# Four programs on one core that follow each other with one meeting: semaphores cleared during the next program, raised on GpSimd alone

## The chip, the core and the metric

The kernel runs on one core of one Trainium2 chip. A core has five engines, each with its own instruction queue and sequencer: TensorE (PE; its weight loads are listed as PEld), VectorE (DVE), ScalarE (ACT), GpSimd (POOL) and SyncE (SP, which here only issues DMAs and waits). The engines are held together by semaphores. A meeting (all-engine barrier) is a point that no engine passes before all five have come to it. Time is the device time of one launch in microseconds (us).

## The reference: what is computed

Two layers act on x, 512 rows of 512 numbers, with a context of 8192 rows of 512:

```
for layer in (L0, L1):
    x = x + cross_attention(layernorm(x), ctx)   # 16 heads of 32
    x = x + self_attention(layernorm(x))
    x = x + mixture_of_experts(layernorm(x))     # 8 experts, top 2 of them per row

L0: q, k normalised per head; a padding mask drops keys at the end of ctx
    self-attention over j >= i; experts 512 -> 2048 -> 512 with silu
L1: a row mask of 512 x 8192, where 1 means -1e9
    self-attention over a window of 64 rows; experts 512 -> 1024 -> 512 with relu^2
```

All of it is float32.

## The kernel before, in words

The work is four programs that `build` (its last lines) hands one after the other to `attention`: L0x is the first cross-attention; L0a is the first self-attention, with the experts L0f behind it; L1x is the second cross-attention; L1a is the second self-attention, with the experts L1f behind it. Inside one program the engines run freely, each with its own code inside one `nc.Block`, and wait for one another through semaphores alone. L0x and L1x loop over blocks of 512 context rows: how many blocks are needed is found out on the chip (padding in L0x, the row mask in L1x), stands as an integer in the SBUF tile CTL, and each engine reads it into a register with `blocks_to_do` (L129, a TENSOR_LOAD of the sequencer) before it enters its loop (`active_loop`, L170 to L181). The loops count from 1 and not from 0 in their semaphores, since a semaphore that is waited for inside such a loop is raised once ahead of the program (`to_raise` collects these; the expert parts have some, too).

In L0x TensorE's order is: two small products for the list of active blocks (L241 to L244), the block count (L129), bias means (L731), keys of the first block (L614), query projections (L625) with the variances and spreads of the head norm (L748 to L760), and then the loop, whose first scores are at L676. Ahead of the loop TensorE waits for the scaled queries (VectorE, L1083). In L1x the order is: block count, four query projections of eight matmul pieces each (L625, 32 in all), a wait for VectorE's last read of them, the loop. GpSimd's part of L0x and L1x begins with memsets (L935 to L942) of the accumulators ACC, PB, PS and BIG.

Between two programs stand three meetings. The block ends in one (its branch is recorded at L1571). `layer_done` then lets GpSimd clear all semaphores of the program that is over (L2080: a drain of GpSimd's pipe and a clearing of a range of semaphores), and a meeting follows (L2081). The next call of `attention` raises the semaphores it needs (`raise_all`, L158, one instruction each, dealt in turn to GpSimd, SP and VectorE) if the program has any, and a third meeting follows (L159). All four programs have some, so that each has this third meeting, the first one at the very start of the kernel.

Of the kernel before, what the change touches and what calls it, by code (L numbers as in the profile page):

```python
# [18 lines left out]
DC = D // P  # L19
# [6 lines left out]
KT_ = KB // P  # L26
# [125 lines left out]
def raise_all(nc, m):  # L152

    raises, m.raises = m.raises, []
    if not raises:
        return
    for j, (sem, amount) in enumerate(raises):
        (nc.gpsimd, nc.sync, nc.vector)[j % 3].sem_inc(sem, amount)  # L158
    nc.all_engine_barrier()  # L159


def one(j):
# [264 lines left out]
def row_maxima(nc, m, L):  # L427
# [3 lines left out]
    n = L.name + "_max"  # L431
    dyn, norm = L.fixed is None, L.norm
    N = normalised_rows(nc, m, n) if dyn and not L.keys_begun else None
    U = unmasked_blocks(nc, m, n + "_blocks", m.UNMASKED[:, :, :], L.lists) if L.lists is not None else None
    S = active_blocks(nc, m, n + "_active", L.count) if L.first else None
    keys_centred = m.sem(n + "_wk_centred")
    whole = dyn and not L.row_mask
    counting = norm
    wq_loaded, wv_loaded = (m.sem(f"{n}_w{x}") for x in "qv")
    steps_done, centred = m.sem(n + "_dve"), m.sem(n + "_centred")  # L440
    biases_read, q_projected, q_read, query_ready = (m.sem(n + x) for x in ("_bmean", "_qproj", "_qread", "_qfull"))
    q_variance, q_root, q_inverse, q_spread, q_scaled = (m.sem(n + x) for x in ("_qvar", "_qroot", "_qrstd", "_qspread", "_qscaled"))
    zeroed, slots_cleared, slots_zeroed = (m.sem(n + x) for x in ("_zeroed", "_slots", "_parts_zero"))
    if not dyn:
        m.bias_loaded = m.sem(n + "_parts")

    m.fresh = []
    context_loaded, values_context = m.sem(n + "_ctx"), m.sem(n + "_ctxv")
    mask_loaded, k_projected, k_read = m.sem(n + "_mask"), m.sem(n + "_kproj"), m.sem(n + "_kread")
    v_projected, v_read = m.sem(n + "_vproj"), m.sem(n + "_vread")  # L450
    scores_ready, scores_taken, bias_ready = m.sem(n + "_scores"), m.sem(n + "_taken"), m.sem(n + "_bias")
    squared, inverse_ready, keys_final = (m.sem(n + x) for x in ("_sq", "_rstd", "_kfull"))
    maxima_done, mask_summed = m.sem(n + "_block"), m.sem(n + "_summed")
    values_stored = [m.sem(f"{n}_vstored{kb}") for kb in range(KT_)]
    keys_stored = [m.sem(f"{n}_kstored{c}") for c in range(DC)]
    count_loaded, counted = [m.sem(f"{n}_count_mask{u}") for u in range(4)], m.sem(n + "_counted")

    NS = DC * NQ
    QF = m.QF
# [48 lines left out]
    class Parts:  # L508
# [86 lines left out]
        def tensor(pe):  # L595
            if S:
                S.tensor(pe)
                pe.wait_ge(S.listed, S.listed_at)
            nb = blocks_to_do(pe, m, L)
            t = nc.tensor  # L600

            def project_keys(j, x, d):
# [115 lines left out]
            if not dyn:  # L718
                all_keys(0, [0])
                all_queries(0)  # L720
                if U:
                    U.tensor(pe)
                    pe.wait_ge(U.listed, U.listed_at)
                pe.wait_ge(wv_loaded, 16)
                scores(0, False)
                return nb

            if norm:
                pe.wait_ge(S.vectors, 16)
# [13 lines left out]
            if norm:  # L743
# [13 lines left out]
                for half in range(2):  # L757
                    for e in range(2):
                        c = 2 * half + e
# [11 lines left out]
                pe.wait_ge(q_scaled, DC)  # L771
            if not begun:
                pe.wait_ge(wv_loaded, 16)
            pe.wait_ge(q_read, DC)

            def body(i):
# [348 lines left out]
def shifts(nc, m, L, A):  # L1125


    n = L.name
    steps_done, transposed, summed, flags_written = (m.sem(n + x) for x in ("_shift_dve", "_shift_tr", "_shift_sums", "_shift_flags"))
    even_written, odd_written = m.sem(n + "_shift_even"), m.sem(n + "_shift_odd")  # L1130
    R = m.small[:, 0:64]
    parts = m.NMX.rearrange("p (a w) -> p a w", w=HD)
# [178 lines left out]
def weighted_values(nc, m, L, weights, A):  # L1311


    M = shifts(nc, m, L, A)
    slots_cleared, next_loaded = m.sem(L.name + "_slots"), m.sem(L.name + "_next")
    m.fresh = []
    n = L.name + "_pv"
    mask_loaded, scores_ready, exp_ready, product_done, sum_taken = (m.sem(n + x) for x in ("_mask", "_scores", "_exp", "_product", "_psum"))
    added_up, bias_ready, sum_zeroed = (m.sem(n + x) for x in ("_acc", "_bias", "_zeroed"))
    keys_loaded = [m.sem(f"{n}_keys{c}") for c in range(DC)]  # L1320
    steps = [(c, k) for c in range(DC) for k in range(KT_)]
    NS = len(steps)
    dyn = L.fixed is None
    kt = L.order
    whole = dyn and not L.row_mask
    NROW = 4 if whole else 3
# [230 lines left out]

    W = Chip()
    W.parts, W.slots_cleared, W.cleared = Parts, slots_cleared, L.fixed == 0
    W.denominators, W.output_ready = O.denominators_summed, O.projected  # L1560
    return W


def attention(nc, m, L, weights, then=None):
    A = row_maxima(nc, m, L)
    W = weighted_values(nc, m, L, weights, A)
    first, second, third = A.parts, W.parts, then(A, W) if then else None
    if A.first_loads:
        A.first_loads(nc.sync)
    raise_all(nc, m)  # L1570
    with nc.Block() as block:  # L1571
        @block.vector
        def _(dve):
            second.vector(dve, first.vector(dve))
            if third:
                third.vector(dve)

        @block.sync
        def _(sp):
            second.sync(sp, first.sync(sp))  # L1580
            if third:
                third.sync(sp)

        @block.tensor
        def _(pe):
            second.tensor(pe, first.tensor(pe))
            if third:
                third.tensor(pe)

        @block.scalar  # L1590
        def _(act):
            second.scalar(act, first.scalar(act))
            if third:
                third.scalar(act)

        @block.gpsimd
        def _(pool):
            second.gpsimd(pool, first.gpsimd(pool))
            if third:
                third.gpsimd(pool)  # L1600
# [461 lines left out]
def build(nc, d, out):  # L2062
    with ExitStack() as ctx:
        m = Chip()
# [3 lines left out]
        def sb(name, shape, dt=F32):  # L2068
            return ctx.enter_context(nc.sbuf_tensor(name, shape, dt))

        m.open_sems, m.fresh, m.raises = [], [], []

        def sem(name):
            m.open_sems.append(nc.alloc_semaphore(name=name))
            m.fresh.append(m.open_sems[-1])
            return m.open_sems[-1]

        def layer_done():

            nc.clear_and_free_semaphores(m.open_sems)  # L2080
            nc.all_engine_barrier()  # L2081
            m.open_sems = []

        m.sem = sem
        m.X, m.XN, m.XNT = sb("X", [P, NQ, D]), sb("XN", [P, NQ, D]), sb("XNT", [P, DC, T])
        m.BIG = sb("BIG", [P, 8 * DC * KB])
        m.KF, m.CT, m.V = sb("KF", [P, DC, KB]), sb("CT", [P, DC, KB]), sb("V", [P, KT_, D])
# [71 lines left out]
        def second_mixture(A, W):  # L2159
# [1 line left out]

        attention(nc, m, Attention("L1a", "L1a_wq", "L1a_wk", "L1a_wv", "L1a_wo", 3, fixed=1), ((m.WR, "L1f_router"),),
                  second_mixture)
        layer_done()


def laid_out(i):
# [49 lines left out]
```

## Time and profile before

| | |
|---|---|
| median of three timed runs | 1750.29 us (1749.1 to 1751.57) |
| the profiled execution: device time | 1743.46 us |
| its span, first to last instruction | 1741.7 us |
| mean granted TensorE clock in it | 0.963 of full speed (2.4 GHz) |
| TensorE busy with matmuls | 1616.5 us of 1741.7, 93% |
| VectorE, ScalarE, GpSimd busy | 1039.5, 510.9, 101.2 us |

The timed runs and the profiled execution are different executions of one program. Whatever is read from the trace is in the time of the profiled one. In it L0x runs from the start to 488 us, L0a with its experts to 982 us, L1x to 1416 us, and L1a with its experts to the end. Times in a row are us from the span's start. "PEldq", "SPq" and "POOLq" are the sequencers of TensorE, SP and GpSimd: their waits, branches, raises and register loads are not counted as busy.

### The profile page before, as it was taken

How to read it: one execution, taken by the hardware profiler on the slowest of the kernel's cores; microseconds unless marked ns; L12 is line 12 of the kernel's file. 1: busy time of each engine (PE TensorE's matmuls, PEld its weight loads, DVE VectorE, ACT ScalarE, POOL GpSimd, SP SyncE). 2: the span in 40 equal slices, each digit the busy share in tenths (PEclk: the TensorE clock that was granted, in tenths of full speed). 3: DMA queues.
4: the chain of work that ended last, by engine and by line, in shares of the span. 5: the costliest groups of instructions: out<-in, count | busy, mean ns of one | idle time of the engine just before them, and what ended most of it. 6: DMA issues, size and time to landing. Idle time of an engine off the chain costs nothing. (4 is left out here: it accounts for less than half of the span.)

```text
span 1741.7 us, 27796 instructions
## 1 busy us (share of the span) xinstructions
PE 1616.5 (93%) x9406; PEld 752.5 (43%) x9407; DVE 1039.5 (60%) x1683; ACT 510.9 (29%) x771; POOL 101.2 (6%) x82
## 2 busy tenths in 40 slices
PE   6899998999889889999999799999999889989997
PEld 2233333222233366666665333333222234467775
DVE  6577778999846551111111489988979945752223
ACT  2434424888412420010000201112758612210000
POOL 2000001000000101000000400000300000110002
PEclk9899978999989989999999899989999999989999
DMA  4333442121056867666661333230513021229996
GB/s 164 147 105 145 170 163 80 51 57 40 0 123 107 137 260 272 237 233 239 230 233 56 105 116 108 95 116 0 176 36 84 0 85 31 98 96 342 327 328 221
DMA packets 73565, 244.48 MB, mean 140 GB/s; under 512 B 7344, under 2 KB 20544, under 8 KB 53536
## 3 DMA queue, kind: packets, MB, share of 16 engines
q1 hardware_dynamic: 64896, 224.62, 39.4%
q10 hardware_dynamic: 6048, 10.69, 1.6%
q0 software_dynamic: 2560, 8.39, 1.5%
q8 instruction: 35, 0.57, 0.1%
q14 instruction: 26, 0.21, 0.0%
HBM read 218.24 MB, written 35.91 MB: 146 GB/s over the span
## 5 line engine op out<-in xcount | busy, mean ns | idle before, releaser
L1486 ACT ACTIVATE BIG<-banks 128x1024 f32<-128x1024 f32 (+5 forms) x320 | 282.2, 933 | 116.2 <-PE banks L1440 115.5
L1030 DVE CUSTOM_DVE_ANT_0 BIG<-banks,MASK,MX 128x512 bf16<-128x512 f32 (+5 forms) x384 | 229.3, 655 | 66.7 <-issue 38.2
L2007 PEld LDWEIGHTS banks<-KF,BIG 128*128 128x128 f32 x1792 | 226.9, 191 | 13.3 <-issue 13.3
L2007 PE MATMUL banks<-KF,BIG 128*128 128x160 f32 (+1 forms) x1792 | 229.0, 289 | 2.0 <-DVE KF L1734 2.0
L676 PE MATMUL banks<-KF,XN 32*128 32x512 f32 (+4 forms) x1280 | 200.0, 635 | 14.5 <-DVE MX L1030 5.4
L2035 PE MATMUL banks<-BIG,PB 128*128 128x512 f32 x448 | 202.8, 600 | 0.0
L1433 PE MATMUL banks<-XN,KF 32*128 32x512 f32 (+4 forms) x1280 | 185.9, 607 | 6.5 <-ACT BIG L1486 5.0
L1023 DVE TENSOR_REDUCE MXW<-banks 128x2 f32<-128x1024 f32 x128 | 150.3, 1216 | 52.2 <-PE banks L687 51.2
L1536 DVE TENSOR_TENSOR PB<-PB,BIG 128x2048 f32<-128x2048 f32 (+5 forms) x78 | 166.0, 2129 | 13.9 <-ACT BIG L1486 11.3
L651 PE MATMUL banks<-WV,XNT 128*128 128x512 f32 x320 | 161.7, 626 | 0.0
L1400 PE MATMUL banks<-BIG,V 128*32 128x512 f32 (+4 forms) x1280 | 157.7, 563 | 3.2 <-ACT BIG L1486 2.5
L2035 PEld LDWEIGHTS banks<-BIG,PB 128*128 128x128 f32 x448 | 81.5, 190 | 112.9 <-issue 112.9
L676 PEld LDWEIGHTS banks<-KF,XN 32*128 32x128 f32 x1280 | 62.1, 193 | 152.0 <-DVE MX L1030 70.0
L614 PE MATMUL banks<-CT,WK 128*128 128x512 f32 x224 | 113.8, 636 | 4.5 <-DVE small L417 4.5
L1433 PEld LDWEIGHTS banks<-XN,KF 32*128 32x128 f32 x1280 | 63.4, 186 | 122.0 <-issue 76.6
L1924 ACT ACTIVATE PS<-banks 128x512 f32<-128x512 f32 x20 | 11.9, 597 | 332.1 <-PE banks L2035 298.4
L1803 DVE TENSOR_TENSOR PB<-V,banks 128x640 f32<-128x640 f32 x32 | 26.3, 821 | 117.8 <-ACT V L1910 117.8
L651 PEld LDWEIGHTS banks<-WV,XNT 128*128 128x128 f32 x320 | 54.6, 191 | 92.3 <-issue 82.8
L1536 DVE TENSOR_TENSOR PS<-PS,BIG 128x2048 f32<-128x2048 f32 (+5 forms) x39 | 82.9, 2126 | 7.1 <-ACT BIG L1486 6.2
L1798 DVE TENSOR_SCALAR V<-banks 128x512 f32<-128x512 f32 x24 | 16.6, 692 | 118.2 <-PE banks L2007 117.2
L826 ACT ACTIVATE V<-banks 128x512 f32<-128x512 f32 x40 | 23.9, 597 | 209.9 <-PE banks L651 209.9
L1536 DVE TENSOR_TENSOR BIG<-BIG 128x2048 f32<-128x2048 f32 (+5 forms) x39 | 80.4, 2062 | 5.0 <-ACT BIG L1486 4.3
(284 smaller groups left out, 1418.7 us busy)
## 6 DMA issues: line engine op xcount, KB each, us to landing
BIG<-in_L0f_w SPq DMA_DIRECT2D x64, 1024.0 KB, 4.8
BIG<-in_L1f_w SPq DMA_DIRECT2D x48, 1024.0 KB, 5.2
BIG<-in_mask_q SPq DMA_DIRECT2D x16, 1024.0 KB, 9.4
CT<-in_ctx SPq DMA_DIRECT2D x9, 1024.0 KB, 4.8
XNT<-in_ctx SPq DMA_DIRECT2D x8, 1024.0 KB, 5.9
k_saved<-KF SPq DMA_DIRECT2D x32, 256.0 KB, 2.7
v_saved<-V SPq DMA_DIRECT2D x24, 256.0 KB, 2.4
KF<-k_saved SPq DMA_DIRECT2D x24, 256.0 KB, 3.4
```

The source lines that it names most:

```text
L614: last = t.matmul(bank, m.WK[:, d, x * P:(x + 1) * P], KSRC[:, d, :], start=d == 0, stop=d == DC - 1)
L651: last = t.matmul(value_bank(kb), VSRC[:, d, kb * P:(kb + 1) * P], m.WV[:, d, :], start=d == 0, stop=d == DC - 1)
L676: last = t.matmul(m.pair[(2 * at + half) % 3][:, e, k0:k1], QF[rows(g), c, q * P:(q + 1) * P], m.KF[rows(g), c, k0:k1], start=True, stop=n ...
L1023: v.tensor_reduce(m.MXW[:, H * q + h:H * q + h + 2], pair, AX.X, ALU.max).then_inc(scores_taken, 1)
L1030: last = v.tensor_tensor_reduce(m.JUNK[:, 2 * half + e, k0:k1], pair[:, e, k0:k1], bias, 1.0, mx, ALU.add, ALU.max, mx)
L1400: last = t.matmul(m.bank[6 + c % 2][rows(g), q0:q1], m.V[:, kt[k], HD * h:HD * h + HD], m.PE_[:, s % NP, g, q0:q1], start=k == 0, stop=k = ...
L1433: t.matmul(out(g), m.KF[rows(g), c, ks], m.QF[rows(g), c, q0:q1], start=not biases, stop=False)
L1486: a.activation(m.PE_[:, s % NP, 2 * half:2 * half + 2, q0:q1], m.pair[(2 * s + half) % 3][:, :, q0:q1], ACT.Exp).then_inc(exp_ready, 1)
L1536: v.tensor_tensor(dst, dst, m.PE_[:, s % NP, :, q0:q1], ALU.add).then_inc(sum_taken, 1)
L1803: v.tensor_tensor(out, ex, hidden[k % 2], ALU.mult).then_inc(hidden_copied, 1)
L2007: last = t.matmul(out, W1[k][:, d, f * P:(f + 1) * P], XE[:, d, :], start=d == 0, stop=d == DC - 1)
L2035: last = t.matmul(YB, HS[:, 4 * k + f, 0:P], W2[k][:, f, :], start=k + f == 0, stop=(k == NF - 1 and f == 3), skip_group_check=True)
```

## The change

Of the meetings between two programs only the one that ends the block is left. `layer_done` no longer clears anything; it hands the semaphores over as `left_sems`, and GpSimd clears them inside the next call of `attention`, while the other engines go on into the next program. The next program has semaphores of other numbers, so it doesn't need this to be over. GpSimd alone raises what the next program wants raised, one after the other, and no meeting follows: an engine that waits for a raised semaphore waits for the raise as well. Only the expert part needs more: a new semaphore, `counts_free`, is raised last, and each engine waits for it ahead of its expert part. At the end of the kernel what is left is cleared as before, with a meeting behind it.

TensorE reads the block count later: behind the query projections and the waits ahead of the loop. In L0x its wait for the list of active blocks moves along with it. Last, semaphores that a program doesn't use are not allocated (`m.sem(name, used)` gives None), so that there are fewer to clear and to raise: 38 raises in place of 40 at the start of L0x, and 31 in place of 40 ahead of L1x.

The diff, cut to its core (the lines left out give each `m.sem` its `used`, and put the wait for `counts_free` into ScalarE's and SP's code as into VectorE's and TensorE's):

```diff
@@ -154,9 +154,8 @@
     raises, m.raises = m.raises, []
     if not raises:
         return
-    for j, (sem, amount) in enumerate(raises):
-        (nc.gpsimd, nc.sync, nc.vector)[j % 3].sem_inc(sem, amount)
-    nc.all_engine_barrier()
+    for sem, amount in raises:
+        nc.gpsimd.sem_inc(sem, amount)
...
-    keys_centred = m.sem(n + "_wk_centred")
+    keys_centred = m.sem(n + "_wk_centred", norm)
...
@@ -595,8 +595,6 @@
         def tensor(pe):
             if S:
                 S.tensor(pe)
-                pe.wait_ge(S.listed, S.listed_at)
-            nb = blocks_to_do(pe, m, L)
             t = nc.tensor
...
@@ -723,7 +721,7 @@
                     pe.wait_ge(U.listed, U.listed_at)
                 pe.wait_ge(wv_loaded, 16)
                 scores(0, False)
-                return nb
+                return 1
...
@@ -771,6 +769,9 @@
                 pe.wait_ge(q_scaled, DC)
             if not begun:
                 pe.wait_ge(wv_loaded, 16)
+            if S:
+                pe.wait_ge(S.listed, S.listed_at)
+            nb = blocks_to_do(pe, m, L)
             pe.wait_ge(q_read, DC)
...
@@ -1564,33 +1566,43 @@
 def attention(nc, m, L, weights, then=None):
     A = row_maxima(nc, m, L)
     W = weighted_values(nc, m, L, weights, A)
+    counts_free = m.sem(L.name + "_left", then is not None)
+    if m.left_sems:
+        nc.clear_and_free_semaphores(m.left_sems)
+        m.left_sems = []
     first, second, third = A.parts, W.parts, then(A, W) if then else None
     if A.first_loads:
         A.first_loads(nc.sync)
     raise_all(nc, m)
+    if third:
+        nc.gpsimd.sem_inc(counts_free, 1)
     with nc.Block() as block:
         @block.vector
         def _(dve):
             second.vector(dve, first.vector(dve))
             if third:
+                dve.wait_ge(counts_free, 1)
...
         @block.tensor
         def _(pe):
             second.tensor(pe, first.tensor(pe))
             if third:
+                pe.wait_ge(counts_free, 1)
...
@@ -2070,18 +2082,19 @@
 
         m.open_sems, m.fresh, m.raises = [], [], []
 
-        def sem(name):
+        def sem(name, used=True):
+            if not used:
+                return None
             m.open_sems.append(nc.alloc_semaphore(name=name))
             m.fresh.append(m.open_sems[-1])
             return m.open_sems[-1]
 
         def layer_done():
 
-            nc.clear_and_free_semaphores(m.open_sems)
-            nc.all_engine_barrier()
-            m.open_sems = []
+            m.left_sems, m.open_sems = m.open_sems, []
 
         m.sem = sem
+        m.left_sems = []
...
@@ -2161,7 +2174,8 @@
 
         attention(nc, m, Attention("L1a", "L1a_wq", "L1a_wk", "L1a_wv", "L1a_wo", 3, fixed=1), ((m.WR, "L1f_router"),),
                   second_mixture)
-        layer_done()
+        nc.clear_and_free_semaphores(m.open_sems)
+        nc.all_engine_barrier()
```

How instructions move shows in their order on an engine. The first place is TensorE's code from the start of L1x, L625 being the query projections and L129 the read of the block count. Before:

```order
575 L1571 UNCONDITIONAL_BRANCH
576 L1584 UNCONDITIONAL_BRANCH
577 L129 TENSOR_LOAD CTL
578 L129 ISA x2
579 L625 MATMUL banks<-XNT,WQ 128x512 x16
580 L175 UNCONDITIONAL_BRANCH
581 L175 ISA
```

And of the change (line numbers have shifted by a few):

```order
575 L1579 UNCONDITIONAL_BRANCH
576 L1594 UNCONDITIONAL_BRANCH
577 L623 MATMUL banks<-XNT,WQ 128x512 x16
578 L129 TENSOR_LOAD CTL
579 L129 ISA x2
580 L174 UNCONDITIONAL_BRANCH
581 L174 ISA
```

The read has moved from ahead of the projections to behind them, right ahead of the loop's entry (L175, L174 of the change).

The second place is TensorE in L0x: the small products of the list (L241 to L244), the bias means (L731), and further down the last query projections, variances (L748) and spreads (L754). The start of it before:

```order
2 L241 MATMUL banks<-small,CON 16x1
3 L243 MATMUL banks<-small,CON 1x1
4 L244 MATMUL banks<-small,CON 1x16
5 L129 TENSOR_LOAD CTL
6 L129 ISA x2
7 L731 MATMUL banks<-VT,CON 128x4 x2
8 L614 MATMUL banks<-CT,WK 128x512 x12
```

The end of the part ahead of the loop, in the change:

```order
13 L623 MATMUL banks<-XNT,WQ 128x512 x8
14 L746 MATMUL banks<-BIG,CON 32x512 x2
15 L752 MATMUL banks<-BIG,CON 128x512 x4
16 L129 TENSOR_LOAD CTL
17 L129 ISA x2
18 L174 UNCONDITIONAL_BRANCH
19 L174 ISA
```

The read has gone from behind the list to the last place ahead of the loop, behind the spreads of the head norm; the order of the matmuls is the same.

The third place is GpSimd at the meeting between L0a and L1x; L2080 (L1571 of the change) is the clearing, L935 and what follows are the memsets of L1x. The raises are not in this listing. Before:

```order
27 L1571 UNCONDITIONAL_BRANCH
28 L2080 ISA
29 L1596 UNCONDITIONAL_BRANCH
30 L935 MEMSET ACC 128x2048
31 L937 MEMSET ACC 128x64
32 L941 MEMSET PB 128x2048 x2
```

And of the change:

```order
27 L1579 UNCONDITIONAL_BRANCH
28 L1571 ISA x2
29 L1608 UNCONDITIONAL_BRANCH
30 L936 MEMSET ACC 128x2048
31 L938 MEMSET ACC 128x64
32 L942 MEMSET PB 128x2048 x2
```

The clearing stands at the same place in GpSimd's queue, now as two range clears in place of one, as the numbers to be cleared lie in two pieces; the meetings around it are gone, and all raises of L1x follow it on this queue.

## Rows read from the trace of the kernel before

**Rows 1.** the page: busy us of each engine, share of the span, instructions:

```profile
PE 1616.5 (93%) x9406; PEld 752.5 (43%) x9407; DVE 1039.5 (60%) x1683; ACT 510.9 (29%) x771; POOL 101.2 (6%) x82
```

**Rows 2.** stretches: us, busy of PE, PEld, DVE, ACT, POOL, PEclk, DMA share, GB/s:

```profile
488.00:490.20 2.20, 0.00 (x0) 0.00 (x0) 0.00 (x0) 0.00 (x0) 0.00 (x0) 0.72 0.00 0
...
490.20:982.00 491.80, 466.47 (x2566) 272.95 (x2566) 146.90 (x330) 75.19 (x121) 27.01 (x22) 0.97 0.64 193
...
982.00:984.90 2.90, 0.00 (x0) 0.00 (x0) 0.00 (x0) 0.00 (x0) 0.00 (x0) 0.50 0.01 3
```

**Rows 3.** L1571 on PE's sequencer, three stretches: ns min/median/max, first and last start:

```profile
L1571 PEldq EVENT_SEMAPHORE  x1: 51/51/51, 488.0 to 488.0; - x1
...
L1571 PEldq EVENT_SEMAPHORE  x1: 51/51/51, 982.1 to 982.1; - x1
...
L1571 PEldq EVENT_SEMAPHORE  x1: 51/51/51, 1415.8 to 1415.8; - x1
```

**Rows 4.** L159 on PE's sequencer, first hand-over, columns as in 3:

```profile
L159 PEldq EVENT_SEMAPHORE  x1: 51/51/51, 490.2 to 490.2; - x1
```

**Rows 5.** timeline of PE: start, us, instruction, idle before and releaser:

```profile
10.84 1.01 PE L731 MATMUL banks<-VT,CON 128*128 128x4 f32 x4 [1.13 <-DVE CTL L233]
...
490.27 6.41 PE L614 MATMUL banks<-XNT,WK 128*128 128x512 f32 x8 [3.25 <-PEq L159]
...
985.88 16.39 PE L625 MATMUL banks<-XNT,WQ 128*128 128x512 f32 x32 [4.84 <-PEq L159]
...
1417.64 5.24 PE L614 MATMUL banks<-XNT,WK 128*128 128x512 f32 x8 [2.88 <-PEq L159]
```

**Rows 6.** read of the block count, PE's sequencer, at the start:

```profile
L129 PEldq TENSOR_LOAD <-CTL x1: 484/484/484, 9.9 to 9.9; - x1
```

**Rows 7.** entry into the loop of L0x, PE's sequencer:

```profile
L176 PEldq COMPARE_BRANCH  x1: 102/102/102, 63.4 to 63.4; - x1
```

**Rows 8.** timeline of VectorE and PE ahead of L0x's first scores:

```profile
61.85 1.28 DVE L1083 TENSOR_TENSOR XN<-XN,banks 128x512 f32<-128x512 f32 x2 [0.85 <-PE banks L754]
...
64.38 2.09 PE L676 MATMUL banks<-KF,XN 32*128 32x512 f32 x8 [2.56 <-ACT KF L819]
```

**Rows 9.** entry into the loop of L1x, PE's sequencer:

```profile
L175 PEldq MOVE  x1: 35/35/35, 1003.1 to 1003.1; - x1
```

**Rows 10.** timeline of PE, first scores of L1x:

```profile
1004.20 1.97 PE L676 MATMUL banks<-KF,XN 32*128 32x512 f32 x8 [1.93 <-issue]
```

**Rows 11.** raises: GpSimd at the start, SP in two hand-overs:

```profile
L158 POOLq EVENT_SEMAPHORE  x14: 17/17/17, 0.7 to 1.7; - x14
...
L158 SPq EVENT_SEMAPHORE  x9: 17/17/17, 489.1 to 489.6; - x9
...
L158 SPq EVENT_SEMAPHORE  x13: 17/17/17, 983.5 to 984.6; - x13
```

**Rows 12.** GpSimd's drains and clears in the whole span:

```profile
L2080 POOLq DRAIN  x4: 169/217/257, 488.1 to 1740.4; - x4
...
L2080 POOLq EVENT_SEMAPHORE_RANGE_CLEAR  x4: 461/591/759, 488.3 to 1740.7; - x4
```

**Rows 13.** timeline of GpSimd's memsets and of a small VectorE instruction:

```profile
3.61 1.80 POOL L935 MEMSET ACC<- 128x2048 bf16 x1 [3.18 <-POOLq L159]
...
490.24 1.80 POOL L935 MEMSET ACC<- 128x2048 bf16 x1 [189.89 <-POOLq L159]
...
490.35 1.72 DVE L1051 TENSOR_SCALAR VT<-VT 128x4 f32<-128x4 f32 x1
...
994.26 1.80 POOL L942 MEMSET ACC<- 128x2048 f32 x1
```

**Rows 14.** stretches behind the three restarts, columns as in group 2:

```profile
490.20:495.80 5.60, 5.53 (x7) 2.44 (x8) 2.30 (x6) 0.00 (x0) 2.18 (x2) 0.50 0.79 265
...
985.90:990.70 4.80, 4.80 (x6) 2.15 (x7) 1.16 (x1) 0.00 (x0) 4.74 (x4) 0.50 0.76 249
...
1417.60:1420.80 3.20, 3.15 (x4) 1.51 (x5) 1.74 (x2) 0.00 (x0) 2.18 (x2) 0.50 0.55 197
```

More of the change, by code:

```diff
@@ L435, in row_maxima @@
     S = active_blocks(nc, m, n + "_active", L.count) if L.first else None
-    keys_centred = m.sem(n + "_wk_centred")
+    keys_centred = m.sem(n + "_wk_centred", norm)
     whole = dyn and not L.row_mask
     counting = norm
[L439 to L443, printed above, removed]
+    wq_loaded, wv_loaded = m.sem(n + "_wq", norm), m.sem(n + "_wv", not L.keys_begun)
+    steps_done, centred = m.sem(n + "_dve"), m.sem(n + "_centred", norm)
+    q_projected, q_read = m.sem(n + "_qproj"), m.sem(n + "_qread")
+    biases_read, query_ready = (m.sem(n + x, norm) for x in ("_bmean", "_qfull"))
+    q_variance, q_root, q_inverse, q_spread, q_scaled = (m.sem(n + x, norm) for x in ("_qvar", "_qroot", "_qrstd", "_qspread", "_qscaled"))
+    zeroed, slots_cleared, slots_zeroed = m.sem(n + "_zeroed", dyn), m.sem(n + "_slots", L.fixed == 0), m.sem(n + "_parts_zero")
     if not dyn:
@@ L447, in row_maxima @@
     m.fresh = []
-    context_loaded, values_context = m.sem(n + "_ctx"), m.sem(n + "_ctxv")
+    context_loaded, values_context = m.sem(n + "_ctx", dyn), m.sem(n + "_ctxv", dyn)
     mask_loaded, k_projected, k_read = m.sem(n + "_mask"), m.sem(n + "_kproj"), m.sem(n + "_kread")
     v_projected, v_read = m.sem(n + "_vproj"), m.sem(n + "_vread")
[L451 to L456, printed above, removed]
+    scores_ready, scores_taken, bias_ready = m.sem(n + "_scores"), m.sem(n + "_taken"), m.sem(n + "_bias", dyn)
+    squared, inverse_ready, keys_final = m.sem(n + "_sq", norm), m.sem(n + "_rstd", norm), m.sem(n + "_kfull", dyn)
+    maxima_done, mask_summed = m.sem(n + "_block", whole), m.sem(n + "_summed", L.row_mask)
+    values_stored = [m.sem(f"{n}_vstored{kb}", dyn) for kb in range(KT_)]
+    keys_stored = [m.sem(f"{n}_kstored{c}", dyn) for c in range(DC)]
+    count_loaded, counted = [m.sem(f"{n}_count_mask{u}", counting) for u in range(4)], m.sem(n + "_counted", counting)
     NS = DC * NQ
@@ L1128, in shifts @@
     n = L.name
-    steps_done, transposed, summed, flags_written = (m.sem(n + x) for x in ("_shift_dve", "_shift_tr", "_shift_sums", "_shift_flags"))
+    steps_done, transposed, summed, flags_written = (
+        m.sem(n + x, used) for x, used in (("_shift_dve", True), ("_shift_tr", True), ("_shift_sums", L.row_mask), ("_shift_flags", L.row_mask)))
     even_written, odd_written = m.sem(n + "_shift_even"), m.sem(n + "_shift_odd")
@@ L1314, in weighted_values @@
     M = shifts(nc, m, L, A)
-    slots_cleared, next_loaded = m.sem(L.name + "_slots"), m.sem(L.name + "_next")
+    slots_cleared, next_loaded = m.sem(L.name + "_slots", L.fixed == 0), m.sem(L.name + "_next")
     m.fresh = []
     n = L.name + "_pv"
-    mask_loaded, scores_ready, exp_ready, product_done, sum_taken = (m.sem(n + x) for x in ("_mask", "_scores", "_exp", "_product", "_psum"))
-    added_up, bias_ready, sum_zeroed = (m.sem(n + x) for x in ("_acc", "_bias", "_zeroed"))
-    keys_loaded = [m.sem(f"{n}_keys{c}") for c in range(DC)]
+    dyn = L.fixed is None
+    mask_loaded, bias_ready, sum_zeroed = m.sem(n + "_mask", dyn), m.sem(n + "_bias", dyn), m.sem(n + "_zeroed", L.fixed == 1)
+    scores_ready, exp_ready, product_done, sum_taken, added_up = (m.sem(n + x) for x in ("_scores", "_exp", "_product", "_psum", "_acc"))
+    keys_loaded = [m.sem(f"{n}_keys{c}", dyn) for c in range(DC)]
     steps = [(c, k) for c in range(DC) for k in range(KT_)]
     NS = len(steps)
-    dyn = L.fixed is None
     kt = L.order
@@ L1581, in _ @@
             if third:
+                sp.wait_ge(counts_free, 1)
                 third.sync(sp)
@@ L1593, in _ @@
             if third:
+                act.wait_ge(counts_free, 1)
                 third.scalar(act)
```

## The prediction, made before the changed kernel ran

> **What bounds the kernel now.** I read the busy shares first. TensorE has work in 93% of the span [rows 1], so a stretch in which TensorE has none and no other engine has any either is time that can be saved. The table of stretches shows where such time lies: between two programs. In 488.0 to 490.2 us and 982.0 to 984.9 us no engine is busy at all, while between them TensorE is busy 466 of 492 us [rows 2]. I call such a stretch a hand-over. There are three (L0x to L0a, L0a to L1x, L1x to L1a), one more stretch of this kind at the start and one at the end.
>
> Then I read the lines of the meetings. The block's own meeting (L1571) lets TensorE's sequencer go at 488.0, 982.1 and 1415.8 us [rows 3]. Two more meetings follow, one behind the clearing (L2081) and one behind the raising (L159), and the last lets it go at 490.2 in the first hand-over [rows 4]. The first matmul of the next program stands at 490.27, 985.88 and 1417.64 us [rows 5].
>
> **The change, part by part.** *The two meetings go.* The block's meeting stays, so each engine can enter the next program where it now joins the next meeting. From the release at L1571 to the first matmul it is 2.27, 3.78 and 1.84 us [rows 3, 5]. Of that a branch remains, 490.27 - 490.2 = 0.07 us [rows 4, 5]. The second hand-over has a further piece in it: TensorE there reads the number of blocks from SBUF ahead of its first matmul (blocks_to_do, L129), and the change puts this behind the four query projections. So the second stretch is saved whole too. Gain: 2.2 + 3.7 + 1.8 = 7.7 us. The other engines are let go by the same meeting, so their loads and DMAs move by as much; SP, ScalarE and VectorE keep their own read of the block count in L1x and win only the meetings, some 0.9 us less than TensorE. VectorE waits for TensorE there, so TensorE's start counts.
>
> *The read of the block count, where it stands now.* Its price: at the start TensorE begins it at 9.9 us and the matmul behind it stands at 10.84 us [rows 5, 6], 0.9 us. In L1x it now lies between the last query matmul and the loop's entry. The loop is entered at 1003.1 us [rows 9], behind a wait for VectorE's last read of the projections; the last of the 32 query matmuls ends at 985.88 + 16.39 = 1002.27 us [rows 5], and TensorE's sequencer has issued it somewhat earlier. So 0.8 us or more of waiting cover a read of 0.9: I take 0, with up to 0.1 if the cover is short. In L0x it is different. There it now stands behind the wait for the scaled queries. VectorE ends these at 61.85 + 1.28 = 63.13 us [rows 8], TensorE's sequencer is already in the loop's entry at 63.4 us [rows 7], and the first scores follow at 64.38 us [rows 8]. The idle time ahead of those is put down to ScalarE's keys, but the sequencer was still in its branches: the read would have delayed it. So L0x pays 0.9 us, bounds 0 (if a wait for ScalarE's queries covers it) and 0.9. What L0x gets in return, bias means 0.9 us sooner, is worth nothing: the key projections wait for the first context block, whose load SP issues behind its own, unmoved read.
>
> *Raising on GpSimd alone.* 14 raises took from 0.7 to 1.7 us, 0.08 us each [rows 11]. At the start 38 raises now take 38 x 0.08 = 3.0 us, from 0.7 to 3.7, and GpSimd's first memset follows 0.1 us later instead of at 3.61 us [rows 13]: about 0.2 us later. That memset matters, since VectorE's small instruction at 490.35 us took 1.72 us and ended with GpSimd's memset of 490.24 + 1.80 [rows 13]; VectorE's list of active blocks at the start is held in the same way, and SP waits for it. I charge 0.1 us, bounds 0 and 0.5 (a raise more or less on GpSimd, and one held instruction). In L1x GpSimd drains and clears twice, then raises 31: at most 2 x (0.26 + 0.76) + 31 x 0.08 = 4.5 us [rows 11, 12], so it starts its memsets by 986.6 us instead of just behind 984.9 [rows 2] and ends them by 997.7 instead of 994.26 + 1.80 = 996.1 us [rows 13]. In the two other programs only the expert part uses raised semaphores, hundreds of matmuls later. The waits for counts_free fall together with waits that VectorE has already: 0.
>
> *The end.* There is now a second drain and a second clear behind the last meeting, on fewer semaphores together: 0, bounds -0.3 and +1.0 (one more drain and clear, 0.26 + 0.76 [rows 12]). *Semaphores not taken* cost and give nothing but these shorter clears and raises.
>
> *The clock.* At each restart TensorE's granted clock was 0.5, the 1.2 GHz level, for 5.6, 4.8 and 3.2 us [rows 14]. Work in it takes twice as long, so a restart costs 2.8, 2.4 or 1.6 us. If an earlier restart falls elsewhere within these, one hand-over changes by up to 1.2 us either way. I take 0 and keep the spread.
>
> Sum: -7.7 + 0.9 + 0.1 = -6.7 us. The profiled execution took 1743.46 us; 1736.8 is 0.9962 of it. The three timed runs have a median of 1750.29 us, 0.4% above the profiled one, so I scale by the ratio: **1743.6 us**. With four clock phases of up to 1.2 us that rarely point the same way, and the bounds above, the forecast's own range is 1741 to 1746.
>
> A change under 0.2%, 3.5 us, is what a measurement here can hardly tell from none; the line is at 1746.8 us.
>
> **The rivals.**
> *The clock stays up at the first hand-over.* It fell inside that gap: the mean over 488.0 to 490.2 us is 0.72, not 0.5 [rows 2]. With TensorE back at 488.1 it might not fall, and 2.8 us more are won: 1740.8 us. Against it: TensorE had next to nothing to do in the microseconds ahead of the gap either. Chance 0.12.
>
> *The earlier start is kept only in L1x.* If L0a and L1a wait for something that doesn't move, only 3.7 - 1.0 = 2.7 us remain: 1747.6 us. Against it: their inputs are loaded by SP, which is let go by the same meeting. Chance 0.10.
>
> *GpSimd becomes the wait in L1x.* All raised semaphores of L1x now come from one queue that ends up to 4.5 us behind the meeting, at 986.6 us, where all engines left at 984.9 us. If what counts waited for its end, that hand-over would lose 1.7 instead of gaining 3.7: -2.2 + 1.7 - 1.8 + 1.0 = -1.3 us, 1749.0 us. Against it: TensorE's first wait for a raised semaphore is at the scores, 1004.20 us [rows 10], 17 us off. The memsets that then lie later could hold VectorE's row bias, by up to 0.8 us. Chance 0.07.
>
> *Slower: instructions are not there yet.* Now the two meetings give the sequencers time to get the code of the next program. SP's 13 raises in the second hand-over took 1.1 us where 9 took 0.5 us in the first [rows 11]: 0.4 us more than their number explains, and under a meeting that hid it. If each of three hand-overs shows 0.4 us, the time is 1744.8 us; from 2.2 us at each the kernel is no faster, and at 4 us each it takes 1755.6 us. Against it: the branch into the next program took 0.07 us, and the code lies in sequence. Chance 0.07, of which 0.04 beyond the line on the slower side.
>
> The Trainium skill has a rule for this, in "Runtime: NRT & Kernel Launch", section "Instruction fetch mechanics": prefetch is purely sequential, and a taken branch whose target lies outside the window of two pages stalls until that page is fetched. By that rule a hand-over could lose in a stall what it wins in meetings; that SP's raises show a gap fits it, that a branch took 0.07 us does not show it.
>
> **How the numbers follow.** The forecast has 0.64, the others 0.12, 0.10, 0.07 and 0.07. Under 1746.8 us lie the forecast, the first rival and a part of the last: 0.78; beyond 1753.8 us 0.04; between them 0.18. The range 1740.5 to 1748 takes in the forecast and the first two rivals, 0.86.
>
> **What the changed profile would show.** Right: one meeting per hand-over, first matmuls 0.1 us behind it; drains and clears of GpSimd while TensorE works; in L0x the first scores 0.9 us later behind the scaled queries; in L1x the loop's entry no later behind VectorE's last read than now. Wrong: a gap of over 0.5 us between meeting and first matmul (code), L1x's scores later than 18.3 us behind their first query matmul (GpSimd or the read), or granted clocks at 0.5 for longer than 5.6 us behind a restart.

## The result, and the profile after

The changed kernel takes a median of **1739.76 us** over 13 runs (1733.09 to 1750.55); the kernel before, run beside it, 1747.93 us over 13 (1741.46 to 1751.57). The ratio is 0.9957, with a 95% interval of 0.9941 to 0.9974. The forecast was a ratio of 0.9962 and 1743.6 us, with a range of 1740.5 to 1748. So the change gives nearly the ratio that was forecast, and the measured time still lies 0.7 us below the range.

The profiled execution of the changed kernel is not a typical one: it took 1743.83 us, 4 us above the median, and its span of 1742.0 us is 0.3 us longer than that of before. Read as a whole, the two traces would say that nothing was won. Read place by place, they say where the time went.

First the hand-overs. TensorE's sequencer at the one meeting that is left, in three stretches (duration in ns, then start):

```profile
L1579 PEldq EVENT_SEMAPHORE  x1: 51/51/51, 491.7 to 491.7; - x1
...
L1579 PEldq EVENT_SEMAPHORE  x1: 51/51/51, 982.9 to 982.9; - x1
...
L1579 PEldq EVENT_SEMAPHORE  x1: 51/51/51, 1412.8 to 1412.8; - x1
```

and the timeline of TensorE: the first matmuls behind them, and the first scores of L0x and of L1x:

```profile
65.62 2.09 PE L674 MATMUL banks<-KF,XN 32*128 32x512 f32 x8 [3.41 <-ACT XN L847]
...
491.85 5.92 PE L612 MATMUL banks<-XNT,WK 128*128 128x512 f32 x8 [1.12 <-PEq L1579]
...
983.04 16.38 PE L623 MATMUL banks<-XNT,WQ 128*128 128x512 f32 x32 [1.16 <-PEq L1579]
...
1001.35 1.96 PE L674 MATMUL banks<-KF,XN 32*128 32x512 f32 x8 [1.94 <-issue]
...
1412.95 6.17 PE L612 MATMUL banks<-XNT,WK 128*128 128x512 f32 x8 [1.11 <-PEq L1579]
```

From meeting to matmul it is 0.11 us at all three places (the starts of the meetings are rounded to 0.1 us above), where it was 2.27, 3.78 and 1.84 [rows 3, 5]. The releaser in brackets is now L1579, the block's meeting, and no longer L159. In L1x the scores come 1001.35 - 983.04 = 18.31 us behind the first query matmul; before it was 1004.20 - 985.88 = 18.32 [rows 5, 10].

The read of the block count, TensorE's sequencer, in L0x and in L1x, with the entry into L0x's loop between them:

```profile
L129 PEldq TENSOR_LOAD <-CTL x1: 485/485/485, 63.6 to 63.6; - x1
...
L175 PEldq COMPARE_BRANCH  x1: 102/102/102, 64.6 to 64.6; - x1
...
L129 PEldq TENSOR_LOAD <-CTL x1: 311/311/311, 993.4 to 993.4; - x1
...
L174 PEldq MOVE  x1: 35/35/35, 1000.2 to 1000.2; - x1
```

In L1x the sequencer reads at 993.4 us, 6 us before the last of the matmuls that it has already issued ends (983.04 + 16.38 = 999.42), and then waits until 1000.2 for VectorE's last read of the projections. In L0x the read begins when VectorE's last scaled queries are there (62.24 + 1.29 = 63.53 us), and the scores follow 2.09 us behind these instead of 64.38 - 63.13 = 1.25 [rows 8].

```profile
62.24 1.29 DVE L1084 TENSOR_TENSOR XN<-XN,banks 128x512 f32<-128x512 f32 x2 [0.85 <-PE banks L752]
```

GpSimd raises 38 semaphores from 0.7 to 3.6 us and 30 in L1x from 983.9 to 986.2 (the 31st goes with the clear, whose instruction raises it); its memsets in L1x begin at 986.33 us.

```profile
L158 POOLq EVENT_SEMAPHORE  x38: 17/17/17, 0.7 to 3.6; - x38
...
L158 POOLq EVENT_SEMAPHORE  x30: 17/17/17, 983.9 to 986.2; - x30
...
L1571 POOLq EVENT_SEMAPHORE_RANGE_CLEAR  x5: 175/261/481, 492.0 to 1413.3; - x5
```

So the parts that the change touches give 2.27 + 3.78 + 1.84 - 3 x 0.11 - 0.84 = 6.7 us in this very trace. Two other things take it back, in two of the four programs. From its first scores to its block's meeting L0x takes 491.7 - 65.62 = 426.1 us instead of 488.0 - 64.38 = 423.6, and from its first matmul to the last meeting L1a takes 1740.9 - 1412.95 = 328.0 us instead of 1740.4 - 1417.64 = 322.8; L0a and L1x are 0.8 and 0.2 us shorter. The first thing is the granted clock. In 230 to 330 us (the end of L0x's maxima and the start of its values) and in 1525 to 1560 us (the router of the last experts) the columns are us, busy us of PE, PEld, DVE, ACT and POOL, granted clock, DMA share and GB/s; before:

```profile
230.00:330.00 100.00, 92.70 (x529) 30.84 (x530) 77.98 (x64) 45.66 (x78) 4.92 (x4) 0.85 0.30 106
1525.00:1560.00 35.00, 27.52 (x192) 24.58 (x191) 20.03 (x71) 3.69 (x8) 4.52 (x4) 0.80 0.12 36
```

and after:

```profile
230.00:330.00 100.00, 92.68 (x503) 30.62 (x505) 74.83 (x63) 42.91 (x75) 4.92 (x4) 0.81 0.31 106
1525.00:1560.00 35.00, 27.45 (x188) 25.61 (x187) 17.71 (x65) 3.00 (x6) 5.74 (x6) 0.76 0.17 55
```

TensorE is as busy in both, but at 0.04 less clock. An estimate from these rounded clocks is 100 x 0.04 and 35 x 0.04 us of work at 2.4 GHz less, some 4 and 1.4 us; L0x as a whole lost 2.5. This lower clock did not come with the change: in a second trace of the kernel before (E11) the first stretch has it, too,

```profile
230.00:330.00 100.00, 92.71 (x512) 30.88 (x512) 75.43 (x62) 43.64 (x76) 4.93 (x4) 0.81 0.30 106
```

and E10, which keeps all meetings, has 0.76 in the second. The second thing is the last store of expert rows ahead of the final gathers. The list of DMA issues in 1700 to 1725 us ends in KB and us from issue to landing, before:

```profile
y_slots<-PS ACTq DMA_DIRECT2D x1, 256.0 KB, 5.0
```

and after:

```profile
y_slots<-PS ACTq DMA_DIRECT2D x1, 256.0 KB, 8.0
```

It takes 3 us longer, and the gathers at the end wait for it. In the 13 other traces, with the meetings or without, this store takes 5.0 to 6.0 us, so the 3 us belong to this one execution. Neither place has an edit near it.

### The profile page after: what moved, and what is told of

It reads as the page before. It is cut to its first block and busy times, and to the rows that moved or that the text cites. A ratio compares the mean times of both kernels' runs of the same rounds, so it can differ in the third digit from the quotient of the medians.

```text
span 1742.0 us, 27717 instructions
## 1 busy us (share of the span) xinstructions
PE 1621.3 (93%) x9406; PEld 754.9 (43%) x9407; DVE 1037.1 (60%) x1683; ACT 511.1 (29%) x771; POOL 102.1 (6%) x82
```

## The experiments

Time differences of one or two us are smaller than the spread of single runs here, so each experiment was read twice: its ratio for the sum, and its trace for the place.

**E1: the changed kernel once more.** No edit.

> The changed kernel once more, unaltered, beside the kernel before. Theory of the prediction (the three hand-overs are saved whole, the read in L0x costs 0.9 us): ratio 0.996 to the kernel before, and in the profile 0.1 us from the block's meeting to the first matmul at each of the three hand-overs, 0.9 us between VectorE's last scaled query and L0x's first scores more than before. Rival that the level of the three runs shown (1750.29 us) is the true one of the kernel before: its median in these runs is 1749 to 1752 and this kernel's 1742 to 1745. If instead the level was an accident of three runs, the median of before is 1745 to 1749 and this kernel's 1738 to 1742.

Measured: 1742.12 us over 12 runs, before 1748.15 us over 34 (1740.96 to 1755.88); ratio 0.9962 (0.994 to 0.9984). The hand-overs are 0.11 us again. The level of the 34 runs of before goes with the granted clock: 13 of them had a mean granted clock of 0.962 or more and a median of 1742.97 us, 13 had 0.959 or less and a median of 1751.68. The three runs that the prediction was scaled to, 1749.1 to 1751.57, lie in the upper part of this spread.

**E2: the read in L0x put back ahead of the bias means**, in L1x left late:

```diff
                 S.tensor(pe)
+                pe.wait_ge(S.listed, S.listed_at)
+                nb = blocks_to_do(pe, m, L)
...
-            if S:
-                pe.wait_ge(S.listed, S.listed_at)
-            nb = blocks_to_do(pe, m, L)
+            if not S:
+                nb = blocks_to_do(pe, m, L)
```

> The changed kernel, but in L0x the wait for the list and the read of the block count stand again ahead of TensorE's bias means; in L1x the read stays behind the projections. Theory of the prediction: the first scores of L0x come 0.9 us earlier against VectorE's last scaled query (1.25 us behind it as before, not 2.1), nothing else moves: 0.9 us faster than the changed kernel, about 0.9957 of the kernel before. Rival that the read was covered by a wait for ScalarE's keys: no difference, the first scores stay where they are against VectorE's last scaled query.

Measured: 1740.21 us over 11 runs, ratio 0.9943 (0.9921 to 0.9965). Timeline of VectorE and TensorE ahead of the loop:

```profile
61.32 1.28 DVE L1085 TENSOR_TENSOR XN<-XN,banks 128x512 f32<-128x512 f32 x2 [0.84 <-PE banks L754]
...
63.74 2.09 PE L676 MATMUL banks<-KF,XN 32*128 32x512 f32 x8 [2.45 <-ACT KF L821]
```

The scores stand 1.14 us behind the last scaled queries, 0.95 us less than in the changed kernel. The releaser shown, ScalarE's keys, was misleading as the prediction said: the sequencer's own work ended the wait. By the trace this part of the change costs time; 0.95 us is less than the times can tell.

**E3: the kernel before with the late read alone.** The edit is that of the change at `blocks_to_do`.

> The kernel before with one part of the change alone: TensorE reads the block count behind the query projections in both cross-attentions; all meetings stay. Theory of the prediction: the second hand-over, from the block's meeting to the first matmul, is 2.9 instead of 3.78 us, the entry into L1x's loop no later behind VectorE's last read; L0x's first scores 0.9 us later: 0.0 us in sum, ratio 1.000. Rival that the read in L1x isn't covered: 0.9 us slower, 1.0005; such a difference the times can't show, the trace can.

Measured: 1750.31 us over 12 runs, ratio 1.0012 (0.9995 to 1.003), no difference that can be told. In the trace the second hand-over goes from the meeting at 979.0 us to the first matmul at 981.90, 2.9 us, and L1x's scores follow 18.39 us behind:

```profile
981.90 16.50 PE L623 MATMUL banks<-XNT,WQ 128*128 128x512 f32 x32 [3.98 <-PEq L159]
1000.29 1.80 PE L674 MATMUL banks<-KF,XN 32*128 32x512 f32 x8 [1.90 <-issue]
```

So the hand-over is 0.9 us shorter (0.7 against the 3.62 us in E11's trace of the kernel before), and in L0x the scores come 64.97 - 62.98 = 1.99 us behind the scaled queries instead of 1.25: the two nearly cancel.

**E4: the raising meeting alone taken out of the kernel before.**

```diff
-    for j, (sem, amount) in enumerate(raises):
-        (nc.gpsimd, nc.sync, nc.vector)[j % 3].sem_inc(sem, amount)
-    nc.all_engine_barrier()
+    for sem, amount in raises:
+        nc.gpsimd.sem_inc(sem, amount)
```

> The kernel before, with all raises on GpSimd and no meeting behind them; the clearing and the meeting behind it stay, and so does the early read of the block count. Theory of the prediction: TensorE's first matmul follows the clearing's meeting by 0.1 us, 1.0 us with the read in L1x: hand-overs of 1.0, 2.3 and 1.0 us instead of 2.27, 3.78 and 1.84, a gain of 3.6 us, ratio 0.998. Rival that GpSimd's queue of raises becomes the wait: the hand-overs shorten as said, but the first scores of L1x come more than 18.3 us behind their first query matmul.

Measured: 1745.03 us over 12 runs, ratio 0.999 (0.9969 to 1.001): in the direction, but not clear of no change. The trace shows the first matmul behind the clearing's meeting (L2080 there):

```profile
491.49 5.25 PE L613 MATMUL banks<-XNT,WK 128*128 128x512 f32 x8 [2.49 <-PEq L2080]
...
984.49 16.52 PE L624 MATMUL banks<-XNT,WQ 128*128 128x512 f32 x32 [3.33 <-PEq L2080]
```

The hand-overs are 1.48, 2.28 and 1.05 us, 3.1 us less than before where 3.6 was expected: the first clearing with its meeting costs some 1.4 us and not 0.9. The scores of L1x stay 18.43 us behind, so the raises hold nobody.

**E5: one meeting put back into the changed kernel behind the raises.**

```diff
         nc.gpsimd.sem_inc(counts_free, 1)
+    for _ in range(1):
+        nc.all_engine_barrier()
     with nc.Block() as block:
```

> The changed kernel with one meeting put back behind the raises, ahead of each of the four programs; the clearing and the raising stay on GpSimd alone. Theory of the prediction (a hand-over costs what stands ahead of its last meeting): from the block's meeting to the first matmul it takes the drains and clears (0.7 to 0.9 us), the raises (0.08 us each: 29 with counts_free, 31, 21) and a meeting of 0.3 us: about 3.3, 3.7 and 2.7 us in place of 0.11, so some 9.5 us slower than the changed kernel, 1.5 to 3 us slower than the kernel before: ratio 1.001 to 1.002. Rival that the gain came from the later read or the semaphores left out and not from the meetings: ratio 0.996 to 0.997 as without the meeting.

Measured: 1750.83 us over 10 runs, ratio 1.0028 (1.0013 to 1.0043). The block's meeting lets TensorE go at 488.7, 981.7 and 1419.0 us; the first matmuls, released by the meeting put back (L1580), are

```profile
492.53 6.57 PE L612 MATMUL banks<-XNT,WK 128*128 128x512 f32 x8 [4.83 <-PEq L1580]
...
985.40 16.19 PE L623 MATMUL banks<-XNT,WQ 128*128 128x512 f32 x32 [4.74 <-PEq L1580]
...
1421.62 6.24 PE L612 MATMUL banks<-XNT,WK 128*128 128x512 f32 x8 [3.64 <-PEq L1580]
```

The hand-overs are 3.81, 3.68 and 2.64 us (expected 3.3, 3.7 and 2.7), 10.1 together against 7.9 before. One meeting gives back all that the change won, and a little more, since it now waits for raises that one engine does alone. It is the meetings that the gain came from.

**E6: 100 further raises on GpSimd ahead of each program.**

```diff
+    idle = m.sem(L.name + "_idle")
...
+    for _ in range(100):
+        nc.gpsimd.sem_inc(idle, 1)
     raise_all(nc, m)
```

> The changed kernel with 100 further raises of an idle semaphore on GpSimd ahead of the raises of each program: 7.8 us at each of the four places. Theory of the prediction (TensorE's first wait for a raised semaphore in L1x is 17 us behind the meeting): L1x's raises end near 994 in place of 986.3 us, its scores still come 18.3 us behind the first query matmul; at the start and in the two other programs nothing waits so early: 0 to 1 us slower than the changed kernel, ratio 0.996 to 0.997 of the kernel before. Rival that GpSimd's queue is the wait: 7.8 us slower at each place, 15 to 31 us in sum, ratio 1.004 to 1.014.

Measured: 1739.48 us over 8 runs, ratio 0.9964 (0.9945 to 0.9983), as the changed kernel. In L1x the raises end 8 us later against the meeting, and the scores come 991.01 - 972.95 = 18.06 us behind the first query. What nobody expected is at the start. Not only does nothing wait, L0x's first scores stand **3.1 us earlier**:

```profile
5.97 0.15 DVE L223 CAST PICK<-CON 128x128 bf16<-128x128 f32 x1
...
6.85 0.28 DVE L230 TENSOR_SCALAR small<-CON,small 16x16 f32<-16x16 f32 x1
...
62.51 2.09 PE L674 MATMUL banks<-KF,XN 32*128 32x512 f32 x8 [3.40 <-ACT XN L847]
```

In the changed kernel the same two instructions of VectorE, in its list of active blocks, read

```profile
6.13 1.60 DVE L223 CAST PICK<-CON 128x128 bf16<-128x128 f32 x1
...
8.45 1.04 DVE L230 TENSOR_SCALAR small<-CON,small 16x16 f32<-16x16 f32 x1
```

They are held by GpSimd's memsets, which in E6 begin at 11.90 us instead of 3.71. The list gates the load of the first context block.

**E7: the same with 250 raises.**

> The same with 250 further raises, 19.6 us at each place. Theory of the prediction: now GpSimd is late. In L1x its raises end some 22.8 us behind the meeting, 5 us behind the point where TensorE wants its first raised semaphore: L1x's scores come 22 to 24 in place of 18.3 us behind the first query matmul. At the start the raises end at 23.3 us, where TensorE took the first context block at 16.6: 6 to 9 us more. In the two others nothing. Sum 10 to 14 us slower than the changed kernel, ratio 1.002 to 1.004. Rival that GpSimd's queue is the wait everywhere: 4 x 19.6 = 78 us slower; rival that it is never waited for: ratio 0.996.

Measured: 1755.63 us over 5 runs, ratio 1.0065 (1.0037 to 1.0093). Now GpSimd is the wait, and the trace says for whom. TensorE's first keys at the start, VectorE's row bias in L1x, and the scores behind it:

```profile
21.40 4.61 PE L612 MATMUL banks<-CT,WK 128*128 128x512 f32 x5 [12.91 <-POOLq L158]
...
1006.73 1.68 DVE L996 TENSOR_SCALAR MASK<-MASK,RN 128x512 f32<-128x512 int32 x4 [11.14 <-POOLq L158]
...
1010.86 2.09 PE L674 MATMUL banks<-KF,XN 32*128 32x512 f32 x8 [9.20 <-issue]
```

L1x's scores come 1010.86 - 985.51 = 25.35 us behind the first query, 7 us late; L0x's first scores stand at 71.76 us, 6.1 us late. Of 78 us of raises 13 show there. The ratio is some 4 us above the expected 1.002 to 1.004, though its interval reaches into that. TensorE's granted clock was 0.67 in 1008 to 1022 us, behind the wait in L1x; that this is where the 4 us went is not shown. Who waits first in L1x was misjudged, too. It is VectorE, whose row bias wants a raised semaphore some 10 us behind the meeting (its 11.14 us of waiting end 21.3 us behind it), and of those 11 us the scores show 7. E7's raises end 23.5 us behind the meeting and the changed kernel's 3.3, so that, by this estimate, 23.5 - 3.3 - 7.0 = 13 us of raises would still have been free.

**E8: the read of E2, and no meeting behind the last clearing.**

```diff
         nc.clear_and_free_semaphores(m.open_sems)
-        nc.all_engine_barrier()
```

> A version that should beat both: the changed kernel with the read of the block count ahead of the bias means in L0x, behind the projections in L1x, and without the meeting behind the last clearing (the clearing itself stays). Theory of the prediction: 0.9 us from L0x's read, 0.2 us from the meeting at the end, so 1.1 us faster than the changed kernel: ratio 0.9955 to 0.996 of the kernel before. Rival that the read in L0x is covered anyhow: 0.2 us, which only the trace would tell.

Measured: 1741.07 us over 8 runs, ratio 0.9965 (0.995 to 0.998). Its first scores stand at 63.91 us, 1.13 behind the scaled queries, and it ends 0.83 us behind the block's last meeting instead of 1.13. By the trace 1.3 us are won, by the times nothing can be told.

**E9 and E10: GpSimd's memsets of L0x wait for VectorE's last centred key weights**, in E8's version and in the kernel before:

```diff
             g = nc.gpsimd
+            if norm:
+                pool.wait_ge(keys_centred, 3 * DC)
             g.memset(m.NMX, 0.0).then_inc(slots_zeroed, 1)
```

> The version of e8, and in L0x GpSimd waits for VectorE's last centred key weights ahead of its memsets. Theory from the profile of the run with 100 further raises: GpSimd's memsets held VectorE's small instructions of the list of active blocks (a cast of 128x128 took 1.60 us beside them and 0.15 us without, a 16x16 step 1.04 and 0.28), so that the first context block was fetched 2.4 us later than it could be. Without them at that time the first matmul stands near 6.4 in place of 8.05 us, L0x's first scores near 61.5 in place of 65.6 us (3.1 from the memsets, 1 from the read): 4 to 4.5 us faster than the changed kernel, ratio 0.993 to 0.9945 of the kernel before. Rival that the earlier start in that run came from somewhere else (the load of the constants): first matmul at 7.9 to 8.1 us, ratio 0.9955 to 0.9965 as e8.

> The kernel before with the late memsets of L0x alone. Theory that the memsets hold VectorE whatever the change: first matmul near 6.4 in place of 7.95 us, first scores near 61.3 in place of 64.4 us, ratio 0.998. Rival that it was the meeting at the start that delayed the list: first matmul at 7.9 us, ratio 1.000.

Measured: E9 1742.29 us over 12 runs, ratio 0.9961 (0.9941 to 0.9981); E10 1750.18 us over 12, ratio 1.0009 (0.9991 to 1.0028). Half of the theory held: the first matmul stands at 6.68 and 6.61 us in place of 8.05 and 7.95. But the first scores come at 66.31 us in E9 and 66.37 in E10, later than in E8 (63.91) and in the kernel before (64.38). The memsets now fall on VectorE's layer norm, and one small instruction lasts until the end of the fourth (E9):

```profile
16.23 1.80 POOL L939 MEMSET ACC<- 128x2048 bf16 x1 [15.79 <-DVE WK L418]
...
17.36 2.47 DVE L321 BATCH_NORM_STATS2 small<-X 128x6 f32<-128x512 f32 x4 [1.19 <-DMA X<-in_x]
...
20.28 6.90 DVE L326 TENSOR_SCALAR small<-small 128x4 f32<-128x4 f32 x1
```

**E11: the kernel before as a kernel of its own.** No edit.

> The kernel before, unaltered, as a kernel of its own, for its level and for a second profile of it. If the level of the three runs shown was an accident of three runs: median 1746 to 1749 us, single runs from 1741 to 1755 us, which follow the granted clock (0.957 to 0.964), and a ratio of 1.000 to itself. If the level was the true one: median 1749.5 to 1752 us.

Measured: 1748.33 us over 12 runs (1742.25 to 1757.42), ratio to the other runs of before 1.0012 (0.9993 to 1.0032). Over all calls the medians of before were 1747.93, 1748.15, 1746.83, 1747.22 and 1746.87 us. The level of the three runs, 1750.29, was an accident of three.

**E12: as E9, with the memsets behind the list of active blocks.**

```diff
-                pool.wait_ge(keys_centred, 3 * DC)
+                pool.wait_ge(S.listed, S.listed_at)
```

> As e9, but GpSimd's memsets of L0x wait for VectorE's list of active blocks alone, not for the centred weights. Theory from the traces: in e9 the memsets fell on VectorE's layer norm (one step of 128x4 took 6.90 us beside them, 0.17 without), which gave the gain back; from 8 to 19 us they fall on the centring of the key weights, of which only the first part is urgent, and are over before that step. First matmul at 6.4 to 6.7 us, first context block 2 us earlier than in the changed kernel, L0x's first scores at 61 to 62.5 in place of 65.6 us: 3 to 4 us faster than the changed kernel, ratio 0.9935 to 0.995 of the kernel before. Rival that the memsets cost the same wherever they lie in the first 30 us: first scores near 64 us as in e8, ratio 0.9955 to 0.9965.

Measured: **1737.13 us** over 12 runs (1732.87 to 1741.56), before 1746.87 over 17; ratio 0.9949 (0.9932 to 0.9967). It has the lowest median of all; its interval still overlaps that of the changed kernel.

```profile
6.48 0.19 PE L240 MATMUL banks<-small,CON 16*16 16x1 f32 x2 [6.48 <-DVE small L225]
...
20.58 0.17 DVE L326 TENSOR_SCALAR small<-small 128x4 f32<-128x4 f32 x1
...
60.12 2.09 PE L676 MATMUL banks<-KF,XN 32*128 32x512 f32 x8 [2.47 <-ACT XN L848]
```

The first context block is fetched at 9.22 us instead of 11.55, the layer norm's step takes 0.17 us again, and the first scores stand 5.5 us earlier than in the changed kernel, about 1 us of it by the read of E2.

## Why the prediction missed its range, and where its steps held

**The step that failed is the last one, "so I scale by the ratio".** The sum, -6.7 us on the profiled time, became a time in us by a factor of 1750.29 / 1743.46. That takes the median of three runs for the kernel's level. More runs of the same kernel put it at 1746.8 to 1748.3 us (the medians under E11), some 2 to 3.5 us lower, with single runs from 1739 to 1757 us. At 1747.93 us, the level beside the result, the same ratio of 0.9962 gives 1741.3 us, inside the range. The range had the same fault: it was built from the bounds of the costs alone and held no term for the run-to-run spread of the base. The level explains 2.3 us of the distance to the forecast; the other 1.5 (1741.3 to 1739.76) lies inside the interval of the ratio, which is 6 us wide. For the same reason it is luck that the ratio came within 0.0005 of the forecast: the times confirm the sum to 3 us either way, and its parts are confirmed by the traces alone.

**The two meetings, 7.7 us.** Held: 7.6 us in the traces of the result and of E1 (7.4 against E11's hand-overs of 2.23, 3.62 and 1.88 us), none of it with a meeting back (E5).

**The read in L0x, 0.9 us.** Held: 0.84 us, and 0.95 back when it is undone (E2). **In L1x, 0.** Held for the time, but the cover was worked out wrongly: not the 0.8 us between the last matmul's end and the loop, but 6.8 us between the read at 993.4 us and the loop at 1000.2, since the sequencer had issued its matmuls 6 us before the last of them ended.

**GpSimd's raises, 0.1 us.** Held at the start: GpSimd's memset began at 3.71 instead of 3.61 us, VectorE's cast beside it ended at 7.73 instead of 7.63, and the first matmul stood at 8.05 instead of 7.95. But the bounds were 0 and 0.5 us of loss, and the sign turns with a larger delay: memsets that come behind the list bring 3 us (E6) if they don't fall on the next small instructions of VectorE (E9). In L1x the later memsets were to hold VectorE's row bias by up to 0.8 us. They held it by 3.6; before and after:

```profile
996.11 1.66 DVE L995 TENSOR_SCALAR MASK<-MASK,RN 128x512 f32<-128x512 int32 x4
...
993.26 5.22 DVE L996 TENSOR_SCALAR MASK<-MASK,RN 128x512 f32<-128x512 int32 x4
```

It cost nothing, since TensorE's projections covered it: VectorE's last read of them still ended 17.2 us behind the first query matmul, as before. That was luck, as the prediction had not worked out this cover. There 100 raises more cost nothing and 250 cost 7 us (E6, E7), so the rival in which GpSimd becomes the wait exists, some 13 us of raises away.

**The end, 0.** It is 0.14 us shorter, 1.13 instead of 1.27 us behind the last meeting.

**The clock at the restarts, 0 and up to 1.2 us each.** Held. The stretches at 0.50 behind the restarts:

```profile
491.85:496.30 4.45, 4.45 (x6) 1.87 (x7) 0.72 (x6) 0.00 (x0) 1.16 (x1) 0.50 0.64 234
983.00:987.90 4.90, 4.86 (x6) 2.16 (x7) 0.42 (x2) 0.00 (x0) 1.57 (x1) 0.50 0.55 177
1412.90:1417.90 5.00, 4.95 (x6) 2.19 (x7) 0.16 (x2) 0.00 (x0) 2.18 (x2) 0.50 0.70 250
```

Against 5.6, 4.8 and 3.2 us before [rows 14] this is 0.6 us won at the first, nothing at the second, and 0.9 us lost at the third, half of what the meetings gave there. The third varies as much from trace to trace with the meetings or without: its eight matmuls, 5.24 us before and 6.17 here, took 6.73 us in E3, which keeps all meetings, and 5.22 us in E9, which has only the block's:

```profile
1417.74 6.73 PE L612 MATMUL banks<-XNT,WK 128*128 128x512 f32 x8 [2.88 <-PEq L159]
...
1418.97 5.22 PE L614 MATMUL banks<-XNT,WK 128*128 128x512 f32 x8 [1.11 <-PEq L1582]
```

The rival in which the clock stays up at the first hand-over is refuted: it was 0.50 there. The rival in which instructions are not there yet is refuted as well, for TensorE, by 0.11 us at three places. What the prediction left out is the clock far from the restarts: the two traces of the kernel before, at 0.85 and 0.81 in 230 to 330 us, differ by 2.3 us in L0x (423.6 and, in E11, 425.9 us from the first scores to the meeting), twice the 1.2 us that was allowed for a restart.

## What to carry to other kernels

A meeting costs what the slowest engine has to do ahead of it (here raises, clears and drains, E4 and E5). Work that nobody waits for (clearing, raising) belongs on the engine with the most slack, behind the last meeting and ahead of its first consumer, and the margin is to be counted to the first engine that waits, not to TensorE alone. To price a change of a few us, apply the ratio to a level from many runs, and put the spread of the base's own runs into the range: three runs that agree within 2.5 us can all lie on one side of a kernel whose runs spread over more than 15.

## What the runs showed of the hardware that was not expected

GpSimd's memsets hold some instructions of VectorE and not others. Beside them a cast of 128x128 took 1.60 us instead of 0.15, and a step of 128x4 numbers took 6.90 instead of 0.17, while the reductions and statistics next to it kept their time (0.67 and 2.47 us). The Trainium skill says in "SBUF — State Buffer", section "Who interferes with whom", that copies, casts and tensor_scalar can enter a mode in which they contend with GpSimd, each blocking the other for a whole instruction, and that tensor_reduce never does. The traces agree in the kind, but not in the length: the step of 6.90 us waited through the rest of one memset and three whole ones (E9). In L1x the memsets stretched four row-bias steps from 1.66 us to 5.22.

The mean granted clock of single executions of one kernel went from 0.956 to 0.964 while its time went from some 1753 to 1741 us (34 runs of before); the two go together, and why the clock differs is not shown. Such runs are compared safely only over many of them, or place by place in the traces.
